# Output weights of sixteen wide attention heads: (probabilities x values) x weights against probabilities x (values x weights)

### What is the reference?

```python
def _L0_cond2_ref(x, timestep_embed, ada_w, ada_b, qkv_w, qkv_b, out_w, out_b, ...):
    DIM, H, DH = 256, 16, 128
    ada = (timestep_embed @ ada_w + ada_b)[:, None, :]
    shift1, scale1, gate1, shift2, scale2, gate2 = jnp.split(ada, 6, axis=-1)
    x1 = _ln(x) * (1.0 + scale1) + shift1
    qkv = (x1 @ qkv_w + qkv_b).reshape(Bc, Tc, 3, H, DH)
    q, k, v = (qkv[:, :, 0], qkv[:, :, 1], qkv[:, :, 2])
    attn = jnp.einsum('bthd,bshd->bhts', q, k) * DH ** (-0.5)
    attn = jax.nn.softmax(attn, axis=-1)
    attn_out = jnp.einsum('bhts,bshd->bthd', attn, v).reshape(Bc, Tc, H * DH)
    attn_out = attn_out @ out_w + out_b
    x = x + gate1 * attn_out
    x2 = _ln(x) * (1.0 + scale2) + shift2
    h = jax.nn.gelu(x2 @ ffn_w1 + ffn_b1, approximate=False)
    x = x + gate2 * (h @ ffn_w2 + ffn_b2)
```

### What was edited?

For each group the values are now projected feature-major like keys and queries and get their bias at once. TensorE multiplies each head's values of one sequence (128 x 32) by the head's output weights (128 x 256), which gives 32 rows; the four heads of the group go to the four 32-partition strips of a PSUM tile, one tile for each of four sequences. ScalarE copies these into `vw`. The scores are laid out with heads on the strips and sequences along the columns, so that one transpose of the whole tile gives the probabilities with (head, key) on the partitions, and one matmul per sequence with `vw` sums over keys and the four heads at once, into the sequence's 32 rows of the output. Every group runs in the order keys, queries, values, scores, product of the group before, values times weights. The gate projection stands ahead of the last product, the last product is gated, added and measured over 256 columns at once in place of two halves, the output weights are loaded in four parts in place of two, and the quantising steps are spread otherwise over the groups.

```diff
@@ -67,7 +67,7 @@
     "pack1": (P, N1), "pack3": (P, N3), "rows": (P, NR), "late": (P, NL), "b_v2": (1, D),
     "w_emb": (KD, P, 2, KD, P), "w_k1": (P, KD, D), "w_qv1": (2, P, KD, D), "w1_fold": (P, KD, D), "w1_apply": (P, KD, D), "w_k2": (P, KD, D), "w_qv2": (P, 2, KD, D), "w_out2": (P, KD, D),
     "ada_w": (NA, P, KD, ADA), "ada_scale2": (P, KD, D), "w_gate_up": (P, KD, 2 * F), "w_down": (P, KB, D),
-    "w_qkv": (NG, P, KD, 3, HG * DH), "w_out": (2, P, H // 2, D), "w_ff1": (P, KD, FF), "w_ff2": (P, KF, D),
+    "w_qkv": (NG, P, KD, 3, HG * DH), "w_out": (NG, P, HG, D), "w_ff1": (P, KD, FF), "w_ff2": (P, KF, D),
 }
 
 
@@ -135,9 +135,10 @@
         stats, mv, rstd = sb("stats", [P, 12]), sb("mv", [P, 2]), sb("rstd", [P, 2])
         xm, xmod, xmT = sb("xm", [P, D]), sb("xmod", [P, D]), sb("xmT", [P, KD, N])
         qh, kh = [sb(f"qh{j}", [P, HG, N]) for j in range(2)], [sb(f"kh{j}", [P, HG, N]) for j in range(2)]
-        vh, aT = [sb(f"vh{j}", [P, HG * DH]) for j in range(2)], [sb(f"aT{j}", [P, HG, N]) for j in range(2)]
-        hsc, hpr, hpT = sb("hsc", [P, HG, T]), sb("hpr", [P, HG, T]), sb("hpT", [P, HG, N])
-        hm, hi = sb("hm", [P, HG]), sb("hi", [P, HG])
+        vh, vw = sb("vh", [P, HG, N]), [sb(f"vw{j}", [P, B, D]) for j in range(2)]
+
+        hsc, hpr, hpT = sb("hsc", [P, B, T]), sb("hpr", [P, B, T]), sb("hpT", [P, B, T])
+        hm, hi = sb("hm", [P, B]), sb("hi", [P, B])
 
@@ -187,14 +188,20 @@
         FOLD_BANKS = (2, 3)
         ada_ps, gate2_ps = [bank(0), bank(3), bank(2)], bank(6, cols=D)
         xmT_ps = {1: [bank(6, cols=N), bank(7, cols=N)], 2: [bank(5, cols=N), bank(4, cols=N)]}
-        kh_ps, qh_ps = [bank(0), bank(2)], [bank(1), bank(3)]
-        vh_ps, hsc_ps, aT_ps, y3_ps = bank(5), bank(6, cols=P), bank(7), bank(4, cols=D)
-        y3_last = [bank(1, cols=P), bank(2, cols=P)]
-        wsum_ps = [bank(5, cols=2), bank(3, cols=1)]
-
-        def aT_by(g, h):
-
-            return ps[:, 0 if g == NG - 1 and h >= HG // 2 else 7, h * N:(h + 1) * N]
+        kh_ps, qh_ps, vh_ps = bank(0), bank(1), bank(5)
+        hsc_ps, y3_ps, y3_last = bank(6, cols=P), bank(4, cols=D), bank(1, cols=D)
+        wsum_ps = [bank(7, cols=2), bank(3, cols=1)]
+
+        def vw_place(g, b):
+
+            return (2 + b // 2, b % 2) if g < NG - 1 or b < B - 1 else (0, 0)
+
+        def vw_parts(g):
+
+            return [(0, 2), (2, 4)] if g < NG - 1 else [(0, 2), (2, 3), (3, 4)]
+
+        def vw_count(g):
+            return sum(len(vw_parts(n)) for n in range(g))
 
         HF_BANKS = (0, 1, 2, 3, 6, 7)
         hf_ps, y4_ps = [bank(HF_BANKS[m % 6], cols=N) for m in range(KF)], [bank(4, cols=P), bank(5, cols=P)]
@@ -230,13 +237,15 @@
             ("in_pack3", pack3[:, :], a["pack3"]),
             ("in_ada2", ada_scale2[:, :, :], a["ada_scale2"]),
             ("in_w_qkv_g0", w_qkv[0][:, :, :, :], a["w_qkv"][0]),
+            ("in_w_out_g0", w_out[:, 0:HG, :], a["w_out"][0]),
             ("in_w_qkv_g1", w_qkv[1][:, :, :, :], a["w_qkv"][1]),
             ("in_wgu", wgu[:, :, :], a["w_gate_up"]),
-            ("in_w_out0", w_out[:, 0:H // 2, :], a["w_out"][0]),
+            ("in_w_out_g1", w_out[:, HG:2 * HG, :], a["w_out"][1]),
             ("in_w_qkv_g2", w_qkv[2][:, :, :, :], a["w_qkv"][2]),
+            ("in_w_out_g2", w_out[:, 2 * HG:3 * HG, :], a["w_out"][2]),
             ("in_wdn", wdn[:, :, :], a["w_down"]),
             ("in_w_qkv_g3", w_qkv[3][:, :, :, :], a["w_qkv"][3]),
-            ("in_w_out1", w_out[:, H // 2:H, :], a["w_out"][1]),
+            ("in_w_out_g3", w_out[:, 3 * HG:H, :], a["w_out"][3]),
             ("in_w_ff1", w_ff1[:, :, :], a["w_ff1"]),
             ("in_late", late[:, :], a["late"]),
             ("in_w_ff2", w_ff2[:, :, :], a["w_ff2"]),
@@ -504,30 +512,29 @@
 
 
             def project(g, c, dst, made):
-                for h in range(HG):
-                    last = accumulate(dst[:, h * N:(h + 1) * N],
-                                      [(w_qkv[g][:, k, c, h * DH:(h + 1) * DH], xmT[:, k, :]) for k in range(KD)])
-                last.then_inc(sem(made), 1)
-
-            def project_qk(g):
-                loaded(pe, f"in_w_qkv_g{g}")
-                if g >= 2:
-                    pe.wait_ge(sem("kh_kept"), g - 1)
-                    pe.wait_ge(sem("qh_kept"), g - 1)
-                elif g == 1:
-
-                    pe.wait_ge(sem("mod_kept1"), 1)
-                if g == 0:
+                if g == 0 and c == 1:
 
                     for k in range(KD):
                         pe.wait_ge(sem(f"xmT_kept1_{k}"), 1)
                         for h in range(HG):
-                            last = mm(kh_ps[0][:, h * N:(h + 1) * N], w_qkv[0][:, k, 1, h * DH:(h + 1) * DH], xmT[:, k, :],
+                            last = mm(dst[:, h * N:(h + 1) * N], w_qkv[0][:, k, 1, h * DH:(h + 1) * DH], xmT[:, k, :],
                                       start=(k == 0 and h == 0), stop=(k == KD - 1 and h == HG - 1))
-                    last.then_inc(sem("kh_made"), 1)
                 else:
-                    project(g, 1, kh_ps[g % 2], "kh_made")
-                project(g, 0, qh_ps[g % 2], "qh_made")
+                    for h in range(HG):
+                        last = accumulate(dst[:, h * N:(h + 1) * N],
+                                          [(w_qkv[g][:, k, c, h * DH:(h + 1) * DH], xmT[:, k, :]) for k in range(KD)])
+                last.then_inc(sem(made), 1)
+
+            def project_k(g):
+                loaded(pe, f"in_w_qkv_g{g}")
+                if g:
+                    pe.wait_ge(sem("kh_kept"), g)
+                project(g, 1, kh_ps, "kh_made")
+
+            def project_q(g):
+                if g:
+                    pe.wait_ge(sem("qh_kept"), g)
+                project(g, 0, qh_ps, "qh_made")
 
             def project_v(g):
                 if g:
@@ -535,50 +542,44 @@
                 else:
 
                     pe.wait_ge(sem("x1_kept"), 1)
-                if g == 2:
-                    pe.wait_ge(sem("wmean_made"), 1)
-                accumulate(vh_ps, [(xmT[:, k, :], w_qkv[g][:, k, 2, :]) for k in range(KD)]).then_inc(sem("vh_made"), 1)
+                project(g, 2, vh_ps, "vh_made")
 
             def head_scores(g):
                 pe.wait_ge(sem("kh_kept"), g + 1)
                 pe.wait_ge(sem("qh_kept"), g + 1)
                 if g:
                     pe.wait_ge(sem("hshifted"), g)
-                for h in range(HG):
-                    for b in range(B):
+                for b in range(B):
+                    for h in range(HG):
                         seq = slice(b * T, (b + 1) * T)
-                        last = mm(hsc_ps[seq, h * T:(h + 1) * T], qh[g % 2][:, h, seq], kh[g % 2][:, h, seq],
+                        last = mm(hsc_ps[h * QUAD:(h + 1) * QUAD, seq], qh[g % 2][:, h, seq], kh[g % 2][:, h, seq],
                                   start=True, stop=True)
                 last.then_inc(sem("hscores"), 1)
 
+            def values_out(g):
+                loaded(pe, f"in_w_out_g{g}")
+                pe.wait_ge(sem("vh_kept"), g + 1)
+                if g == 0:
+
+                    pe.wait_ge(sem("mod_kept1"), 1)
+                for j, (first, end) in enumerate(vw_parts(g)):
+                    if g:
+                        pe.wait_ge(sem("vw_kept"), vw_count(g - 1) + min(j, 1) + 1)
+                    for b in range(first, end):
+                        n, half = vw_place(g, b)
+                        for h in range(HG):
+                            last = mm(ps[h * QUAD:(h + 1) * QUAD, n, half * D:(half + 1) * D], vh[:, h, b * T:(b + 1) * T],
+                                      w_out[:, g * HG + h, :], start=True, stop=True)
+                    last.then_inc(sem("vw_made"), 1)
+
             def attend(g):
-                pe.wait_ge(sem("vh_kept"), g + 1)
                 pe.wait_ge(sem("hpT_made"), g + 1)
-                if g:
-                    pe.wait_ge(sem("aT_kept"), g)
-                for h in range(HG):
-                    last = mm(aT_by(g, h), vh[g % 2][:, h * DH:(h + 1) * DH], hpT[:, h, :], start=True, stop=True)
-                    if g == NG - 1 and h == HG // 2 - 1:
-                        last.then_inc(sem("aT_made"), 1)
-                last.then_inc(sem("aT_made"), 1)
-
-            def project_out(g):
-                loaded(pe, f"in_w_out{2 * g // NG}")
-                pe.wait_ge(sem("aT_kept"), g + 1)
-                if g < NG - 1:
-                    for h in range(HG):
-                        n = g * HG + h
-                        last = mm(y3_ps, aT[g % 2][:, h, :], w_out[:, n, :], start=(n == 0), stop=(n == H - HG - 1))
-                    if g == NG - 2:
-                        last.then_inc(sem("y3_made"), 1)
-                    return
-
-                for c in range(2):
-                    for h in range(HG):
-                        if c == 0 and h == HG // 2:
-                            pe.wait_ge(sem("aT_kept"), g + 2)
```

(143 more changed lines are left out.)

### Where does the old version spend its time?

One profiled execution on the slowest core, in us unless ns is written; L12 is line 12 of the kernel. 1 busy time (PEld: TensorE's weight loads), 2 busy tenths in 40 slices (PEclk: granted clock), 3 DMA queues, 4 the chain that ended last, 5 costly groups with the idle time before them and its releaser, 6 DMA issues. The chain is left out here.

```text
span 89.8 us, 2054 instructions; the slowest of 8 cores (89.0 to 89.8 us)
## 1 busy us (share of the span) xinstructions
PE 80.3 (89%) x803; PEld 62.6 (70%) x803; DVE 57.0 (63%) x156; ACT 33.9 (38%) x84; POOL 17.6 (20%) x49
## 2 busy tenths in 40 slices
PE   5995989989988899999999999999999999949660
PEld 1584868768856698598599859986793999615240
DVE  0676038623766751376379588997868983786870
ACT  5130397523340215249614721504007586405200
POOL 6686224985000005000000000000000620000000
PEclk9999999999999999999999999999999999999995
DMA  1989989999989999999999999960000000000002
GB/s 46 149 287 299 308 290 325 326 298 345 367 303 358 325 326 321 337 339 317 372 323 310 354 369 319 333 241 4 0 0 0 4 7 0 0 0 0 4 0 58
DMA packets 4188, 18.79 MB, mean 209 GB/s; under 512 B 593, under 2 KB 978, under 8 KB 3026
## 3 DMA queue, kind: packets, MB, share of 16 engines
q1 hardware_dynamic: 4034, 18.59, 64.2%
q10 hardware_dynamic: 144, 0.07, 0.3%
HBM read 18.52 MB, written 0.13 MB: 208 GB/s over the span
## 5 line engine op out<-in xcount | busy, mean ns | idle before, releaser
L347 PE MATMUL ps<-xmT,w_qkv_g 128*128 128x128 f32 x112 | 13.3, 277 | 0.0
L347 PEld LDWEIGHTS ps<-xmT,w_qkv_g 128*128 128x128 f32 x112 | 12.9, 192 | 0.1
L353 PE MATMUL ps<-warm 128*128 128x512 bf16 x36 | 10.2, 428 | 1.1 <-POOL eps L264 1.1
L764 ACT ACTIVATE kh<-ps,pack 128x128 f32<-128x128 f32 x16 | 4.6, 368 | 8.8 <-PE ps L347 6.8
L347 PE MATMUL ps<-w_qkv_g,xmT 128*128 128x512 f32 x16 | 7.6, 599 | 0.0
L353 PEld LDWEIGHTS ps<-warm 128*128 128x128 bf16 x36 | 3.7, 108 | 5.0 <-issue 1.4
L336 POOL TENSOR_TENSOR xc<-mod,late 128x256 f32<-128x256 f32 x1 | 0.7, 729 | 32.9 <-DVE mod L1081 32.9
L571 PE MATMUL ps<-w_out,aT 128*128 128x256 f32 x24 | 5.9, 388 | 0.0
L963 DVE TENSOR_TENSOR qh<-ps,pack 128x512 f32<-128x512 f32 x4 | 2.8, 692 | 3.8 <-PE ps L347 3.8
L571 PEld LDWEIGHTS ps<-w_out,aT 128*128 128x128 f32 x24 | 4.4, 190 | 1.0 <-issue 0.5
L992 DVE STREAM_TRANSPOSE hpT<-hpr 32x128 f32<-32x128 f32 x16 | 4.8, 303 | 0.3
(11 more groups left out here) (203 smaller groups left out, 162.5 us busy)
## 6 DMA issues: line engine op xcount, KB each, us to landing
w_qkv_g<-in_w_qkv SPq DMA_DIRECT2D x4, 1536.0 KB, 25.9
w_out<-in_w_out SPq DMA_DIRECT2D x2, 1024.0 KB, 31.7
w_ff<-in_w_ff SPq DMA_DIRECT2D x2, 1024.0 KB, 37.1
wgu<-in_w_gate_up SPq DMA_DIRECT2D x1, 1408.0 KB, 24.7
ada_w<-in_ada_w SPq DMA_DIRECT2D x2, 512.0 KB, 10.1
rows<-in_rows SPq DMA_DIRECT2D x1, 768.0 KB, 12.9
wdn<-in_w_down SPq DMA_DIRECT2D x1, 768.0 KB, 31.8
late<-in_late SPq DMA_DIRECT2D x1, 640.0 KB, 38.8
```

Of the source, the lines that this page charges most:

```text
L347: last = mm(dst, w, m, start=(k == 0), stop=(k == len(pairs) - 1))
L353: mm(ps[:, b, :], warm[:, :], warm[:, :].unsqueeze(1).broadcast_to([P, 4, P]), start=True, stop=True)
L764: last = f(kh[g % 2][:, h, :], kh_ps[g % 2][:, h * N:(h + 1) * N], ACT.Identity, bias=qkv_b[:, n:n + 1])
```

### What were the times without the change?

| | us |
|---|---|
| time, median of 2 runs | 92.53 (91.92 to 93.14) |
| profiled execution, its time | 91.55 |
| profiled execution, span of the slowest core | 89.8 (cores 89.0 to 89.8) |
| TensorE matmuls busy | 80.3 (89%) |
| TensorE weight loads busy | 62.6 (70%) |
| VectorE busy | 57.0 (63%) |
| ScalarE busy | 33.9 (38%) |
| GpSimd busy | 17.6 (20%) |

### Did it help?

Slower: a run takes 1.3% more time than it did.

Median 93.58 us against 92.88 us for the kernel before in the same sessions. These medians, with a quotient of 1.0075, take in executions in which some cores ran late or at a lower clock; without those the ratio is 1.0129, with a 95% interval of 1.0084 to 1.0173: about 1.2 us more, slower, but by less than 2%. The execution that was profiled took 94.88 us with a span of 93.0 us.

A forecast was written before the change was run, and what follows sets the result against it. TensorE was taken as the bound: a group goes from 8.6 to about 8.5 us, but copy waits, the gate product and a longer end make statistics 1.8 us later at 2.1 us a group; forecast 94.0 us, between 92.2 and 96.6.

The forecast's parts named there:

- the forecast's own working, 0.5 us at 1.8 us a group and 1.8 us at 2.1: Followed from group 0's start, statistics complete later than 67.73: 0.5 us with values times weights at 1.8, 1.8 at 2.1.
- TensorE bounds the stage, DMA doesn't: Large heads: TensorE busy without a gap from 46 to 63 us; weights are there before they are asked for.
- Values times weights in strips, 1.8 to 2.5 us, taken as 2.1: Per group, 32 passes of 256 columns: 1.8 to 1.9 us if four strips stream together, 2.5 at the nearest row's rate.
- a short group of 68-column passes: Nearest row with 32-wide strips: 32 passes of 68 columns in 0.68 us, against 1.1 columns per ns for whole-width passes.
- The new product costs 0.45 to 0.6 us: Per group on TensorE, 8 passes into strips cost 0.45 to 0.6 us where the old product took 0.9.
- TensorE waits for VectorE's copy of the values, 0.6 us in group 0 and 0.25 us where quantising stands ahead of it: The product no longer hides VectorE's 0.69 us copy: about 0.6 us in group 0, 0.25 us behind quantising.
- Keys, queries, values and scores keep their time: Per group on TensorE, these projections and scores stay at 5.9 us.
- The gate product adds 0.95 us to the path: End of the stage: the gate product, 0.95 us, comes onto the path ahead of the last product.
- VectorE takes 1.4 us behind the last product in place of 1.0: End of the stage: gate, sum and statistics over 256 columns take 1.4 us in place of 1.0.
- The other side, a faster kernel: Strips better than four-fold, 1.5 us per group, waits close: about 90.5 us; chance of over 2% faster 0.09.

### Why was the prediction right, and which of its steps were not?

The forecast was 94.0 us, 1.5 us more than before, with 2.1 us a group for values times weights as the likeliest case; 1.0129 of 92.53 us is 93.7 us. That the sum came out near is in part luck, because two errors stood against each other: the strip products were cheaper than assumed (by 0.9 us over four groups), the waits larger (by 0.7 us). With the measured 1.87 us the forecast's own working, 0.5 us at 1.8 us a group and 1.8 us at 2.1, gives about 0.8 us more for the stage, where 1.26 us were measured.

**Main cause of the outcome.** The stage of the large heads takes TensorE 1.26 us longer, because new waits and a product on the path cost more than the cheaper product of probabilities saves. The output weights, now multiplied with the values, cost TensorE nearly what they cost before, and the new product saved 2.65 us together with the scores. Against that, TensorE waits in every group for the values to be copied out of PSUM (1.78 us in all), the gate product stands ahead of the last product (1.06 us, of which 0.43 us can be had back by moving it), and less of VectorE's work behind the last product is hidden (0.36 us). The remaining 0.71 us are small increases in the projections, the output weights and the sum of weight sizes, which no run took apart. With the copy of the values split between ScalarE and VectorE and the gate product moved back behind the last product, the stage fell from 38.51 to 37.06 us, below the 37.25 us of the kernel before; moving the gate product alone gave 38.08 us. So 1.45 us were removed without touching the products, more than the 1.26 us that the change had cost in the stage. The kernel with both still measured 1.0053 times the time of the kernel before (1.0012 to 1.0095). Its cores' spans are on average 0.18 us shorter than before, but the device time beyond the slowest core's span, from its first to its last instruction, is 2.08 us where it was 1.73 (1.94 in the changed kernel), and that part of the outcome is not explained.

The account of TensorE on core 4, from the start of one kind of work to the start of the next, before and after, in us:

| part of the stage | before | after | difference |
|---|---|---|---|
| keys, queries, values | 21.76 | 22.13 | +0.37 |
| scores and products, with the waits | 5.63 | 4.76 | -0.87 |
| output weights | 7.24 | 7.47 | +0.23 |
| sum of weight sizes, in group 2 | 0.14 | 0.25 | +0.11 |
| gate product ahead of the last product | 0 | 1.06 | +1.06 |
| end of the last product to the transposes | 2.48 | 2.84 | +0.36 |
| sum | 37.25 | 38.51 | +1.26 |

The -0.87 us is 2.65 us less (a wait of 0.16 us of the kernel before among it) and 1.78 us of waits. The shortest seen, without a wait, are 0.28 us for scores and 0.43 us for the product (in group 1 of the kernel with the split copy); measured by them the waits ahead of values times weights were 0.69 us in group 0 (0.97 less 0.28), 0.25 in group 1 (0.96 less 0.71) and 0.42 in groups 2 and 3 each (1.13 less 0.71).

**Step by step.**

- *TensorE bounds the stage, DMA doesn't.* Right. In the timeline no work of the stage waits for a load, and VectorE's 4.8 us less changed nothing. The loads are not far off: with the keys of the next group projected earlier, one core waited 0.40 us for them.
- *Values times weights in strips, 1.8 to 2.5 us, taken as 2.1.* Too dear: 1.87 us. The estimate leaned on a short group of 68-column passes that ran at 3.2 columns per ns; 32 passes of 256 columns in 1.87 us are 4.4. That four strips in use are the reason is shown: with all passes of a group written to one strip, the group took 7.00 us.
- *The new product costs 0.45 to 0.6 us.* Right, or a little under: 0.43 us between other strip work, 0.57 us ahead of whole-width passes.
- *TensorE waits for VectorE's copy of the values, 0.6 us in group 0 and 0.25 us where quantising stands ahead of it, in groups 2 and 3: 1.1 us in all.* The mechanism was right, this size was the term that failed: 1.78 us. Group 1, counted as free, waited 0.25 us, and groups 2 and 3 waited 0.42 us each, since the product that was to cover the copy is shorter than the 0.45 to 0.6 us booked for it when strips follow.
- *Keys, queries, values and scores keep their time.* Nearly: the projections took 0.37 us more over the stage; why is not shown.
- *The gate product adds 0.95 us to the path.* It stands there with 1.06 us, but behind it another wait was hidden: moved behind the last product, it gave back 0.43 us and left TensorE idle for 0.59 us until ScalarE had copied the last weighted values. The time that work takes on the path is not the time that its removal saves.
- *VectorE takes 1.4 us behind the last product in place of 1.0.* 1.59 against 1.20 us from the end of the product to the aggregation: the difference was right. With the last product made in two column halves again the stage grew by 0.25 us: the first half came only 0.22 us sooner, and six steps on halves took VectorE 1.82 us where three took 1.38.
- *The other side, a faster kernel: strips better than four-fold, 1.5 us per group, and no waits.* It did not come: the strips gave 3.8 times one strip, 1.87 us a group.

One cost that the sum did not have shows where the next group's keys were projected ahead of values times weights: the same passes took 5.75 us a group instead of 5.55, with two more changes between whole-width passes and strips. That gave 0.37 us back of the 0.96 us of waits it closed. The Trainium skill, TensorEngine Tiling (Array Packing), section Key Properties, has it that changing the tiling mode drains TensorE while going from tile to tile within a mode does not. By that rule, each group of the changed kernel pays twice, as a group before paid around its scores, and the 0.2 us for two more changes agree with it. The same section says that tiles work in parallel, and 7.00 us against 1.86 us agrees. The Trainium skill, TensorE: Matmul & The Clock Gate, section Measured speedup vs the span model, has 2.38 times for three column tiles; with four this case shows 3.8 times.

### What carries over to other kernels?

Here 32 passes of 256 columns into four 32-partition strips took 1.87 us, nearly the 1.83 us of 8 whole-width passes, so a factorisation with four times the passes can be almost free on TensorE; what it costs has to be looked for in the copies between its products, which stand where a longer product used to cover them. Shorten such a copy by splitting it over two engines and two PSUM banks while the projection still runs: that closed 1.02 us, where filling the waits with whole-width passes gave 0.37 us. Work of the same tile width in the wait should not pay for the change of width; no run here tried it. And before a piece of work is counted as removable from the path, look for the next wait that ends behind it.

### What did the runs show of the hardware that was not expected?

- Values times weights took 1.90 us with four passes in a row to the same strip, against 1.87 us with two, while with a single strip a pass of 256 float32 columns took 0.219 us. Were the passes started strictly in order, each waiting for its strip, four in a row would start over 0.66 us and the group would take over 5 us (an estimate from the 0.219 us); so TensorE gets past passes that wait for their strip.
- Two more changes between whole-width passes and strips in a group cost 0.2 us, about 0.1 us for each.
- The same 32 score passes took 0.28 us when strip passes followed and 0.38 us when whole-width passes did; the product into strips took 0.43 and 0.57 us.
